# Weight splits of the expert steps: which engine makes the low and the high parts, and in which order VectorE and ScalarE take them

**Profiler page.** How to read it: one execution, slowest core, us unless ns; L and a number is a source line. 1 busy time by engine, 2 the same in 40 slices (tenths; PEclk the granted TensorE clock), 3 DMA queues, 4 the chain that set the end, 5 groups by cost and what they waited for, 6 DMA issues and landing times.

```text
span 1287.2 us, 31447 instructions
## 1 busy us (share of the span) xinstructions
PE 1231.3 (96%) x10447; PEld 1174.0 (91%) x10447; DVE 994.6 (77%) x2680; ACT 877.9 (68%) x2261; POOL 706.1 (55%) x1104
## 2 busy tenths in 40 slices
PE   7899999999999999999999998999979999999978
PEld 5899999999999999999999998999969998999868
DVE  6898888888899888888888896454436888888824
ACT  5788888887878888888888874453215776677612
POOL 5766656666688655564655787876150333222540
PEclk9999999999999999999999999999989999999979
DMA  6060000000000005000000100110043777777521
GB/s 188 2 239 18 19 2 18 18 2 18 26 2 26 26 2 189 27 10 18 27 25 3 34 22 30 34 35 8 1 175 100 232 238 248 256 254 247 176 74 58
DMA packets 74384, 100.60 MB, mean 78 GB/s; under 512 B 5617, under 2 KB 53617, under 8 KB 74225
## 3 DMA queue, kind: packets, MB, share of 16 engines
q1 hardware_dynamic: 72688, 94.40, 22.5%
q0 software_dynamic: 1536, 4.20, 1.0%
HBM read 84.16 MB, written 14.42 MB: 77 GB/s over the span
## 4 chain that ended last, share of the span: by engine, by line
PE 75%; DVE 11%; ACT 6%; issue 5%; POOL 2%; DMA 0%; DVEq 0%; ACTq 0%; POOLq 0%
PE ps_pj L51 8%; PE ps_pj L53 8%; PE ps_pj L52 8%; PE ps_t L941 8%; PE ps_s L931 8%; PE ps_pv L954 7%; ACT probs L1256 3%; PE ps_aux L51 3%; PE ps_aux L53 3%; PE ps_aux L52 3%; PE ps_s L51 3%; PE ps_s L52 3%; PE ps_s L53 3%; PE ps_pv L51 2%; PE ps_pv L52 2%
## 5 line engine op out<-in xcount | busy, mean ns | idle before, releaser
L663 POOL TENSOR_SCALAR probs<-probs,inv 128x256 f32<-128x256 f32 x512 | 235.6, 479 | 225.2 <-DVE inv L1490 224.4
L1256 ACT ACTIVATE probs<-scores,nb 128x256 f32<-128x256 f32 x512 | 253.7, 497 | 19.5 <-DVE nb L1480 18.9
L1480 DVE CUSTOM_DVE_ANT_0 scores<-ps_s,maskf 128x256 f32<-128x256 f32 x512 | 186.9, 421 | 51.5 <-PE ps_s L931 49.3
L1263 ACT ACTIVATE probs_t_hi<-ps_t 128x512 fp32r<-128x512 f32 x256 | 150.6, 589 | 105.8 <-PE ps_t L941 105.8
L1494 DVE TENSOR_TENSOR probs_t_lo<-ps_t,probs_t_hi 128x512 fp32r<-128x512 f32 x256 | 173.0, 676 | 0.8 <-ACT probs_t_hi L1263 0.7
L941 PE MATMUL ps_t<-ident,probs 128*128 128x128 f32 x1024 | 140.0, 279 | 0.6 <-POOL probs L663 0.6
L954 PE MATMUL ps_pv<-probs_t_lo,v_stack 128*128 128x256 f32 x512 | 130.3, 287 | 0.7 <-issue 0.7
L954 PE MATMUL ps_pv<-probs_t_hi,v_stack 128*128 128x256 f32 x512 | 127.6, 282 | 0.0
L941 PEld LDWEIGHTS ps_t<-ident,probs 128*128 128x128 f32 x1024 | 109.7, 141 | 17.9 <-POOL probs L663 0.9
L51 PE MATMUL ps_pj<-xq_hi,wq_lo 128*128 128x256 f32 x368 | 115.5, 314 | 4.3 <-POOL wk_lo L710 4.2
L797 POOL TENSOR_TENSOR wk_lo<-raw,wk_hi 128x512 fp32r<-128x512 f32 x16 | 20.7, 1295 | 170.1 <-ACT wk_hi L1361 170.1
(11 more groups left out here) (284 smaller groups left out, 4558.2 us busy)
## 6 DMA issues: line engine op xcount, KB each, us to landing
raw<-in_L_ffn_W SPq DMA_DIRECT2D x96, 512.0 KB, 3.8
slot_rows<-hin SPq DMA_DIRECT2D x3, 768.0 KB, 5.8
rows<-in_x SPq DMA_DIRECT2D x8, 256.0 KB, 2.7
after_self<-rows SPq DMA_DIRECT2D x8, 256.0 KB, 2.1
rows<-after_self SPq DMA_DIRECT2D x8, 256.0 KB, 2.8
cin<-in_ctx SPq DMA_DIRECT2D x8, 256.0 KB, 3.2
after_cross<-rows SPq DMA_DIRECT2D x8, 256.0 KB, 2.2
stage<-in_L_xattn_fc_w SPq DMA_DIRECT2D x2, 1024.0 KB, 9.1
```

The source lines that it names most:

```text
L663: last = pool.tensor_scalar(PR[:, h, t, :], PR[:, h, t, :], inv[:, h, t:t + 1], 1.0, ALU.mult, ALU.mult)
L1256: last = act.activation(PR[:, h, t, :], SM[:, h, t, :], ACT.Exp, bias=nb[:, h, t:t + 1], scale=-1.0, accum_out=sums[:, h, t:t + 1])
L1263: act.activation(flat(PT[0][:, i % 2, h, :, :]), ps_t[h][:, :], ACT.Copy).then_inc(t_hi, 1)
L1480: last = dve.tensor_tensor_reduce(SM[:, h, t, :], ps_s[h][:, t * S:(t + 1) * S], maskf[:, i // PAIRS % 2, :], -SCALE, -LOWEST, ALU.add, AL ...
```

**Starting point.**

| | before |
|---|---|
| median of 3 runs | 1291.95 us (1288.96 to 1293.76) |
| the profiled execution's own time | 1288.96 us |
| its span | 1287.2 us |
| PE busy | 1231.3 us (96%) |
| DVE busy | 994.6 us (77%) |
| ACT busy | 877.9 us (68%) |
| POOL busy | 706.1 us (55%) |
| 1040 to 1080 us: PE, DVE, ACT, POOL busy | 38.62, 33.91, 27.41, 9.04 us of 40 |

**Reference program.**

```python
def geglu(x, w1, w2, w3):
    return jax.nn.gelu(x @ w1, approximate=False) * (x @ w2) @ w3
xf = x.reshape(-1, C)                      # 2048 x 256
shared = geglu(xf, w1s, w2s, w3s)          # 256 -> 1024 -> 256
idx = jnp.argmax(xf @ Wg, axis=-1)         # one of 8 experts for each token
final = jnp.zeros_like(xf)
for e in range(N_EXPERTS):
    y = geglu(xf, W1[e], W2[e], W3[e])
    final = final + jnp.where((idx == e)[:, None], y, 0.0)
return (shared + final).reshape(B, T, C)
```

**Change tried.** Five things change. ScalarE makes the high parts of pieces 0 to 9, and VectorE those of pieces 10 and 11. GpSimd makes all odd low parts in every step, VectorE the even ones. In two-tile and shared steps both ScalarE and VectorE take `gelu_glu(step, j)` or `gate(step, j)` ahead of the high or low part of chunk j-1. In one-tile steps VectorE takes weight low 2 ahead of `lo_single(step, 0)` and weight low 4 ahead of `lo_of_x`. ScalarE has two pieces fewer behind `hi_of_x` there.

```diff
+ACT_PIECES = WPIECES - 2
-def low_on_pool(load, n):
-    return n % 2 == 1 and load >= 1 and ORDER[load - 1] == "S"
...
         def half_split(eng, load, half):
-            eng.wait_ge(w_lo_dve, LOW_DVE[HALVES * load + half])
-            wait(eng, w_lo_pool, LOW_POOL[HALVES * load + half])
+            eng.wait_ge(w_lo_dve, HALVES * load + half + 1)
+            eng.wait_ge(w_lo_pool, HALVES * load + half + 1)
...
@@ gpsimd
             def weight_lo(load, n):
                 src, hi, lo = weight_piece(load, n)
-                pool.wait_ge(w_hi, WPIECES * load + n + 1)
+                if n < ACT_PIECES:
+                    pool.wait_ge(w_hi, ACT_PIECES * load + n + 1)
+                else:
+                    pool.wait_ge(w_hi_dve, 2 * load + n - ACT_PIECES + 1)
                 pool.tensor_tensor(lo, src, hi.bitcast(F32), ALU.subtract).then_inc(w_lo_pool, 1)
...
             for load in range(SLOTS + 1):
-                for n in range(WPIECES):
-                    if low_on_pool(load, n):
-                        weight_lo(load, n)
+                for n in range(1, WPIECES, 2):
+                    weight_lo(load, n)
@@ scalar
                     weight_hi(load, (4, 5))
                     hi_of_x(("x", step + 1))
-                    weight_hi(load, (6, 7, 8, 9))
+                    weight_hi(load, (6, 7))
                     hi_single(step, 1)
-                    weight_hi(load, (10, 11))
+                    weight_hi(load, (8, 9))
                     continue
...
                 for j in range(1, HP):
+                    gelu_glu(step, j)
                     hi_glu(step, j - 1)
-                    gelu_glu(step, j)
                     if splits:
                         weight_hi(load, (2 * j, 2 * j + 1))
...
                 if splits:
-                    weight_hi(load, range(8, WPIECES))
+                    weight_hi(load, (8, 9))
@@ vector
+            def weight_hi(load):
+                weights_free(dve, load, ACT_PIECES)
+                dve.wait_ge(raw_in[ACT_PIECES // 2], 16 * (load + 1))
+                for n in range(ACT_PIECES, WPIECES):
+                    src, hi, lo = weight_piece(load, n)
+                    dve.tensor_copy(hi, src).then_inc(w_hi_dve, 1)
...
                 if is_single(step):
                     gate(step, 0)
                     weight_lo(load, 0)
+                    weight_lo(load, 2)
                     if is_single(step - 1):
                         finish(step - 1)
                     lo_single(step, 0)
                     gate(step, 1)
+                    weight_lo(load, 4)
                     lo_of_x(("x", step + 1))
-                    weight_lo(load, 2)
-                    weight_lo(load, 4)
                     weight_lo(load, 6)
                     lo_single(step, 1)
                     weight_lo(load, 8)
+                    weight_hi(load)
                     weight_lo(load, 10)
                     continue
...
                 if splits:
-                    weight_lows(load, (0, 1))
+                    weight_lo(load, 0)
                 for j in range(1, HP):
+                    gate(step, j)
                     lo_of_hidden(step, j - 1)
-                    gate(step, j)
                     if splits:
-                        weight_lows(load, (2 * j, 2 * j + 1))
+                        weight_lo(load, 2 * j)
...
                 if splits:
-                    weight_lows(load, range(8, WPIECES))
+                    weight_lo(load, 8)
+                    weight_hi(load)
+                    weight_lo(load, 10)
```

More of the change, by code:

```diff
@@ L393, in fused @@
         raw_in = [sem(f"raw_in{h}") for h in range(HALVES)]
-        w_hi, w_lo_dve, w_lo_pool = sem("w_hi"), sem("w_lo_dve"), sem("w_lo_pool")
+        w_hi, w_hi_dve, w_lo_dve, w_lo_pool = sem("w_hi"), sem("w_hi_dve"), sem("w_lo_dve"), sem("w_lo_pool")
         tr_done, ranked = sem("tr_done"), sem("ranked")
@@ L514, in load_raw @@
                     if load >= 1:
-                        sp.wait_ge(w_lo_dve, LOW_DVE[HALVES * (load - 1) + half])
+                        sp.wait_ge(w_lo_dve, HALVES * (load - 1) + half + 1)
                         sp.sem_inc(sp_gate, 1)
-                        wait(sp, w_lo_pool, LOW_POOL[HALVES * (load - 1) + half])
+                        sp.wait_ge(w_lo_pool, HALVES * (load - 1) + half + 1)
                         sp.sem_inc(sp_gate, 1)
@@ L1556, in lo_of_x @@
                 dve.tensor_tensor(x_part(lo, step), x_bank(step), x_part(hi, step).bitcast(F32), ALU.subtract).then_inc(x_lo, 1)
+            def weight_hi(load):
[4 more added lines that the diff above has]
+                    dve.tensor_copy(hi, src).then_inc(w_hi_dve, 1)
             def weight_lo(load, n):
                 src, hi, lo = weight_piece(load, n)
-                dve.wait_ge(w_hi, WPIECES * load + n + 1)
+                if n < ACT_PIECES:
+                    dve.wait_ge(w_hi, ACT_PIECES * load + n + 1)
+                else:
+                    dve.wait_ge(w_hi_dve, 2 * load + n - ACT_PIECES + 1)
                 dve.tensor_tensor(lo, src, hi.bitcast(F32), ALU.subtract).then_inc(w_lo_dve, 1)
[L1563 to L1566, removed]
             def finish(step):
```

**Forecast.** The prediction took TensorE to bound the routed stage. Its terms, +5 us (one-tile order), +10 us (bank waits) and +5 us (late first gate), made +20 us, taken as +17 us for overlap: 1309 us, range 1296 to 1324 us.

**Outcome.** New time over old: 1.0068, so slower.

The changed kernel took 1299.59 us (median of 5 runs, 1298.3 to 1301.15) against 1290.24 us for the kernel before beside it: ratio 1.0068, 95% interval 1.0052 to 1.0086. It is slower, by about 9 us, half of what was forecast (17). The profiled execution has a span of 1296.9 us.

What follows compares the result with a forecast made beforehand.

Steps and rivals of the forecast that it cites:

- 0.34 us twice in each of 15 steps: Two-tile and shared steps: gate(j) ahead of lo_of_hidden(j-1) frees the next product's bank late; 0.34 us per wait, +10 us.
- At most 11 us to gain from the one-tile step: One-tile step: TensorE's wait before the second down product, 1.4 us eight times, could go; at most 11 us.
- forecast as 1.2 us: One-tile step: a second weight low ahead of the first gt_lo makes the first down product wait about 1.2 us.
- The third low ahead of xq_lo: One-tile step: a third weight low ahead of xq_lo, which opens the next step, costs about 0.8 us more.
- 2.0 us lost against 1.4 won: One-tile step: VectorE's new order loses 2.0 us and wins 1.4 us, eight times: +5 us.
- A late first gate after a one-tile step: After a one-tile step: VectorE finishes two weight highs and a slowed low before the first gate; 0.7 us, seven steps, +5 us.
- The 3 us taken off for overlap: Whole sum: some of the stalls will overlap, so +20 us was taken as +17 us.
- The other side that the forecast named: Two-tile steps: lows and GpSimd hardly collide, VectorE catches up, 11 us go, bank waits partly remain; about 1285 us.
- ScalarE's relief is off the path: ScalarE: having less work to do was claimed to lie off the path; no gain was put in the sum.
- little comes free on VectorE: Two-tile steps: VectorE loses six lows of 0.64 us, but the remaining six share time with GpSimd, so little is freed.

**Why the forecast had the side right and the size wrong.**

**The main cause.** The kernel is slower because in two-tile and shared steps VectorE now takes the gate of chunk j ahead of the low part of chunk j-1, and this low part is what frees the bank for gate product j+1. That order alone, in the kernel before, cost 9.9 us (1300.55 us, ratio 1.0069, 1.0052 to 1.0086), on VectorE alone 10.5 us, and putting it back in the changed kernel gave 12.5 us back (1287.07 us). The forecast named it and put it at 0.34 us twice in each of 15 steps, 10 us. In a two-tile step the trace has 1.82 us in place of 1.56 from gate product 1 to 2, and 1.73 to 1.74 from 2 to 3. The first spacing inside these two products is 0.19 and 0.22 us in place of 0.12. Together (0.26 + 0.18 + 0.07 + 0.10) this is 0.61 us a step, 9 us in 15 steps. This step of the forecast was right.

**At most 11 us to gain from the one-tile step.** The wait of 1.38 us before the second down product did go. In its place came one of 1.06 us before the first, forecast as 1.2 us and named: low 2 stood in front of the first gt_lo. Counted from start to start, wait and product together, the old wait cost 1.60 us (3.04 us in place of 1.44) and the new one 1.29 us (3.04 in place of 1.75), so this exchange is a small win of 0.3 us in each of eight steps. Both waits were named rightly and nearly right in size.

**The third low ahead of xq_lo, 0.8 us in eight steps: this step failed.** The forecast said that low 4, now ahead of the low part that opens the next step (xq_lo), makes that step start 0.8 us late. After, VectorE and TensorE, one-tile step:

```profile
1065.20 0.68 DVE L1557 TENSOR_TENSOR wk_lo<-raw,wk_hi 128x512 fp32r<-128x512 f32 x1
...
1065.80 0.68 DVE L1542 TENSOR_TENSOR xq_lo<-ps_t,xq_hi 128x512 fp32r<-128x512 f32 x1
...
1066.32 0.60 PE L1086 MATMUL ps_t<-ident,gelu 128*128 128x128 f32 x4
...
1066.68 0.36 PE L51 MATMUL ps_pj<-xq_hi,wk_lo 128*128 128x256 f32 x1
```

Low 4 took 0.68 us, since it started just as one low of GpSimd ended and 0.3 us before the next, and xq_lo was there in time: the next step began 0.36 us after the start of the transposes, as in the kernel before. For the one-tile step the forecast set 2.0 us lost against 1.4 won, +5 us in all; it gave -2.5 us (8 x 0.3).

**A late first gate after a one-tile step, 0.7 us in seven steps: this step failed too.** The forecast said that two weight highs and a slowed low hold up VectorE's first gate of the two-tile step, and TensorE with it. The gate does start after them (1071.18), but TensorE does not wait for it: before the next gate, at 1074.22, VectorE stood idle for 1.26 us. The 5 us of this estimate are not there. A late engine that catches up before the next wait costs nothing.

**The sum.** The forecast was +20 us, taken down to +17 for stalls that overlap. +10 for the order held; the two failed terms make up the difference: +5 was -2.5, and +5 was nothing. That gives 7.5 us, and 8.8 us is what the ratio says (0.0068 x 1290). The 3 us taken off for overlap stand for neither, and no run shows such an overlap. The other side that the forecast named, about 1285 us, had VectorE catching up in two-tile steps, which it did, and the whole 11 us gone, of which only 2.5 went.

**"ScalarE's relief is off the path": wrong, and it hid a gain.** That little comes free on VectorE was right (992.1 us busy against 994.6). But the change also moves ScalarE's weight highs 8 and 9 of a one-tile step behind the high part of its second chunk, and the forecast put ScalarE's side at nothing. The new division of work alone (odd lows always on GpSimd, two highs on VectorE, highs 8 and 9 later) made the kernel 7.1 us faster than before (1283.52 us). This does not come from the lows that VectorE gave up: with the kernel before changed only in that ScalarE makes highs 8 and 9 later, the time was 1282.17 us, 9.6 us below the kernel before, and a pair of steps took 27.66 us against 27.67 with the division. GpSimd's low 9 then starts after VectorE's low 6 and not before it, low 6 takes 0.68 us in place of 1.78, and the old wait falls from 1.38 to 0.3 us. So the old wait needed no new places of the lows to shrink, and moving lows 2 and 4 forward took half of the gain back by the times (1287.07 us with them forward, 1283.52 without), and 0.8 of 1.1 us by the pairs (28.46 and 27.67 us, 28.77 before). The gain of 2.5 us in the one-tile step is what was left of it.

**The path from before to after**, each step a run: 1290.65 us before, 1283.52 with the new division, 1287.07 with lows 2 and 4 forward, 1299.59 with the gate ahead of the low part as well.

The Trainium skill's page "SBUF — State Buffer", section "Who interferes with whom", says that a VectorE instruction with two SBUF inputs contends with a GpSimd instruction that reads SBUF, and that "only the shared port pair causes contention, and it's an exclusive lock". The traces agree: the same low takes 0.68 us when it starts ahead of GpSimd's and 1.78 us when it starts behind. Gates and low parts that read one operand from PSUM kept 0.67 to 0.70 us beside a running GpSimd low, as the same section has it for at most one SBUF input.

What stays open: putting the order back gave 12.5 us but the order alone cost 9.9. Counted in the traces from the dense steps to the last matmul, the two are closer: 11.5 us (480.58 against 469.06) and 10.3 us (482.68 against 472.39). Of this, 9 us are the 0.6 us in each of 15 steps. Most of the rest lies in shared steps: the fourth one, in which TensorE stands still for most of 10 us and its granted clock falls to 0.50 (its lower level, 1.2 GHz), took 28.84 us before, 30.49 after and 28.62 with the order put back. How much of that is the clock was not separated.

**What to carry to other kernels.**

In a fixed list, ask of each instruction which bank or buffer it frees and when the next writer wants it: two instructions in the other order cost 0.6 us a step here, with the engine idle right ahead of them. Where two engines take turns at a shared resource, price an instruction from its place in the timeline, not by a mean, and look also for a third engine that can release the rival later (9.6 us for moving two instructions on ScalarE). Put a late engine into a sum only if a wait ends on it before it catches up.

**What the runs showed of the hardware.**

- A weight low of 128x512, both inputs in SBUF: 0.68 us on VectorE alone and up to 1.8 us where it starts while GpSimd's is running; on GpSimd 1.29 us alone and up to 1.8 us beside VectorE. VectorE's lows of 1.5 us and more end about 0.55 us after GpSimd's low does (1064.08 against 1063.52 us): they run one after the other.
- A lead of 0.02 us was enough: low 6 at 1061.86 and GpSimd's low at 1061.88, and it was VectorE that took 0.68 us. With the division of the work alone the lead was the same, and the two took 0.68 and 1.81 us.
- VectorE's copies of the weight highs, SBUF to SBUF, are held up in the same way: two in 0.75 us, and in 1.86 us where a GpSimd low was running.
